# The one-hot of first keys, made in two steps by GpSimd and VectorE

### What does this kernel compute?

```python
def _L0_ffn_ref(x, w_q, keys, expert_down, expert_up, norm_w):
    ...
    sim1 = jnp.einsum('bthd,hkd->bthk', q[..., 0, :], keys[:, :, 0, :])
    sim2 = jnp.einsum('bthd,hkd->bthk', q[..., 1, :], keys[:, :, 1, :])
    s1, i1 = jax.lax.top_k(sim1, K)
    s2, i2 = jax.lax.top_k(sim2, K)
    all_idx = (i1[..., :, None] * NKEYS + i2[..., None, :]).reshape(b, t, H, K * K)
    all_sc = (s1[..., :, None] + s2[..., None, :]).reshape(b, t, H, K * K)
    fs, pk = jax.lax.top_k(all_sc, K)
    fi = jnp.take_along_axis(all_idx, pk, axis=-1)
    wd = expert_down[fi]
    wu = expert_up[fi]
    hidden = jax.nn.gelu(jnp.einsum('btd,bthkd->bthk', xn, wd), approximate=False)
    hidden = hidden * jax.nn.relu(fs)
    return jnp.einsum('bthk,bthkd->btd', hidden, wu)

x = x + _L0_attn_ref(xn, ...) + _L0_ffn_ref(xn, ...)
xn = _layernorm(x, axis=-1)
x = x + _L1_attn_ref(xn, ...) + _L1_ffn_ref(xn, ...)
```

### Which lines change?

GpSimd subtracts 0 to 31 from firstT into chosenT, waiting for firstT and for TensorE's reads of the round before; VectorE waits for GpSimd's semaphore and replaces each element of chosenT by whether it is zero. The place of the compare in VectorE's order is as before.

```diff
+            def body(f, m_, a, q):
+                if m_ is None:
+                    return
+                pool.wait_ge(s.l0_first, m_ + 1)
+                if m_:
+                    pool.wait_ge(s.l0_coef_ps, m_ * 2)
+                pool.tensor_tensor(chosenT[:].rearrange("p (t a) -> p t a", a=NKEYS), bc(firstT[:], 2, NKEYS),
+                                   bc(cst[:, C_IOTAST:C_IOTAST + NKEYS], 1, P), ALU.subtract).then_inc(s.l0_diff, 1)
+
+            rounds(pool, body)
             pool.wait_ge(s.zeroed, 16 * NZ)
...
                 if i is None:
                     return
-                v.wait_ge(s.l0_first, i + 1)
-                if i:
-                    v.wait_ge(s.l0_coef_ps, i * 2)
-                tt(chosenT[:].rearrange("p (t a) -> p t a", a=NKEYS), bc(firstT[:], 2, NKEYS),
-                   bc(cst[:, C_IOTAST:C_IOTAST + NKEYS], 1, P), ALU.is_equal).then_inc(s.l0_chosen, 1)
+                v.wait_ge(s.l0_diff, i + 1)
+                ts(chosenT[:], chosenT[:], 0.0, None, ALU.is_equal).then_inc(s.l0_chosen, 1)
```

### What does the profiler show before the change?

One profiled execution on the slowest core, in us unless ns is written; L12 is line 12 of the kernel. 1 busy time (PEld: TensorE's weight loads), 2 busy tenths in 40 slices (PEclk: granted clock), 3 DMA queues, 4 the chain that ended last, 5 costly groups with the idle time before them and its releaser, 6 DMA issues. The chain is left out here.

```text
span 1214.3 us, 52597 instructions
## 1 busy us (share of the span) xinstructions
PE 966.8 (80%) x23048; PEld 709.1 (58%) x23048; DVE 890.9 (73%) x3407; ACT 513.0 (42%) x1108; POOL 97.3 (8%) x86
## 2 busy tenths in 40 slices
PE   0566878888798888898898988898989887647995
PEld 0445656566666566666575666666666656214995
DVE  2284878788889888979797979797979864352563
ACT  0222334535354545444444545353627270413552
POOL 2000000000000000000000000000000000054775
PEclk9967888989999999989999999999999998656998
DMA  9200000000000000000000000000000000611442
GB/s 270 75 2 2 8 3 8 8 9 7 9 6 10 7 9 8 8 7 9 8 8 8 9 7 9 8 9 8 8 8 8 8 8 8 213 43 55 62 58 24
DMA packets 34949, 31.55 MB, mean 26 GB/s; under 512 B 4768, under 2 KB 29888, under 8 KB 34592
## 3 DMA queue, kind: packets, MB, share of 16 engines
q1 hardware_dynamic: 24976, 16.87, 4.8%
q0 software_dynamic: 7456, 9.46, 4.1%
q10 hardware_dynamic: 2288, 1.85, 0.5%
HBM read 16.75 MB, written 11.48 MB: 23 GB/s over the span
## 5 line engine op out<-in xcount | busy, mean ns | idle before, releaser
L832 ACT ACTIVATE nmT<-banks 128x256 bf16<-128x256 bf16 x16 | 6.2, 384 | 367.5 <-PE banks L468 367.5
L699 PE MATMUL banks<-up,hid 32*64 32x128 f32 x4096 | 136.3, 294 | 25.0 <-DVE hid L1243 23.8
L1329 DVE TENSOR_REDUCE smax<-banks 128x6 f32<-128x768 f32 x128 | 119.4, 952 | 43.6 <-PE banks L458 43.4
L699 PEld LDWEIGHTS banks<-up,hid 32*64 32x64 f32 x4096 | 131.3, 148 | 27.9 <-issue 27.7
L657 PE MATMUL banks<-cst,scored 128*64 128x128 f32 x2048 | 140.6, 284 | 8.4 <-ACT scoredT L832 6.1
L657 PEld LDWEIGHTS banks<-cst,scored 128*64 128x64 f32 x2048 | 113.2, 140 | 39.3 <-issue 27.5
L679 PE MATMUL banks<-scoredT,chosenT 64*32 64x32 f32 x8192 | 97.5, 202 | 47.0 <-issue 44.7
L998 ACT ACTIVATE pT<-banks 128x768 f32<-128x768 f32 x128 | 103.5, 808 | 49.4 <-PE banks L488 48.7
L679 PEld LDWEIGHTS banks<-scoredT,chosenT 64*32 64x32 f32 x8192 | 85.7, 113 | 61.4 <-issue 58.2
L365 POOL DMA_INDIRECT xsorted<-scoredT,dest_u x31 | 29.8, 961 | 1065.9 <-DVE dest_u L1400 1056.8
L1222 DVE SCALAR_TENSOR_TENSOR scored<-scored,tau 128x256 f32<-128x256 f32 x256 | 104.0, 478 | 0.0
(11 more groups left out here) (192 smaller groups left out, 1737.0 us busy)
## 6 DMA issues: line engine op xcount, KB each, us to landing
xs<-xsorted SPq DMA_DIRECT2D x39, 65.0 KB, 1.9
xsorted<-hid POOLq DMA_DIRECT2D x5, 455.0 KB, 12.5
up<-in_L_ffn_expert_up POOLq DMA_DIRECT2D x4, 512.0 KB, 12.3
xn1rows<-xn SPq DMA_DIRECT2D x16, 128.0 KB, 1.8
out_dram<-xall SPq DMA_DIRECT2D x16, 128.0 KB, 2.6
scored<-in_L_ffn_w SPq DMA_DIRECT2D x1, 2048.0 KB, 9.6
xall<-in_L_attn_hidden_states SPq DMA_DIRECT2D x3, 640.0 KB, 28.7
QT<-nmT SPq DMA_DIRECT2D x96, 4.0 KB
```

Of the source, the lines that this page charges most:

```text
L699: ins = mm(bank[4 + r][r % 2 * GROUP:(r % 2 + 1) * GROUP, 0:D], hid[r * NKEYS:(r + 1) * NKEYS, c, k * GROUP:(k + 1) * GROUP], up[r * NKEYS ...
L832: return act.activation(o, i_, ACT.Copy)
L1329: v.reduce_max(smax3[:, lo:hi + 1:hi - lo], banks[:, b:b + 2, 0:384].rearrange("p e (n k) -> p e n k", n=3), axis=AX_X).then_inc(s.l1_max, 1)
```

### How fast was the old version?

| | before |
|---|---|
| median of 3 runs | 1229.07 us (1224.54 to 1235.34) |
| the profiled execution | 1216.07 us, span 1214.3 us |
| PE busy | 966.8 us, 80% |
| DVE busy | 890.9 us, 73% |
| ACT busy | 513.0 us, 42% |
| POOL busy | 97.3 us, 8%, x86 |
| the compare into chosenT on DVE | 70.7 us, x16 |

### What was expected?

VectorE was taken to bound the kernel, TensorE hardly less busy. A loss of 7.9 us less a gain of 2.2 made 5.7 a round, 91 us (94 with the skill's figure); predicted 1314 us, 1255 to 1368 in 8 of 10 cases.

### What happened to the run time?

The edit cost 5.0% of the run time.

| | before | after |
|---|---|---|
| median | 1226.8 us (1219.9 to 1235.34, 4 runs) | 1288.55 us (1285.05 to 1294.81, 4 runs) |
| ratio to before | | 1.0505, 95% interval 1.0425 to 1.0585 |
| the profiled execution | 1216.07 us | 1294.81 us |
| DVE busy | 890.9 us | 954.3 us |
| POOL busy | 97.3 us, x86 | 213.3 us, x102 |

The kernel is slower by 61.75 us in the medians, on the mean 3.9 us for each of the 16 rounds.

The account below looks back on a forecast made before the run.

Parts of the forecast that it names:

- That VectorE would stand from the rot instruction until GpSimd ends: VectorE, from its first instruction with two SBUF inputs: loses 7.9 us, 5.7 net a round, 91 in all; 6 in 10.
- The length of GpSimd's instruction: Subtraction on GpSimd: one to two and a half times VectorE's 4.42 us, likeliest twice, 8.8 us, ending at about 635.7.
- The 1314 us put on record: Whole kernel: predicted time, 1255 to 1368 us in 8 of 10 cases; slower by over 1% given 0.93.
- The compare at 2.2 us: VectorE's compare with one input: estimated 2.2 us for 4096 elements, in place of the two-input compare's 4.42 us a round.
- A round, put at about 57 us: Whole kernel: one round takes about 57 us, and there are 16.
- The wait of 4.4 us for GpSimd's result: VectorE before its compare: waits 4.4 us for GpSimd's subtraction, loses 2.2 us net a round, 35 us over the rounds.
- That a saving on VectorE of 2.2 us a round is worth 35 us: VectorE's own work: the one-input compare takes 2.2 us off each round, 35 us in all.
- a GpSimd that disturbs nothing: Rival, GpSimd's subtraction: takes 4.4 us, done by 631.2, 2.2 us a round saved, 1194 us; faster by over 1%: 0.03.
- little slack absorbs a delay: After the compare: little absorbs the loss, since kv_sb is done at 643.58 and TensorE uses it at 643.87.

### Why was the prediction right in its main step, and which steps missed?

**The main cause.** GpSimd's subtraction, which reads SBUF for 7.1 us a round, halts VectorE at its first instruction with two SBUF inputs. That is an instruction of the rotary step (its tile is rot), 0.29 us long before; it takes 6.28 us in a common round and some 6 us in 15 of 16, and ends 0.16 us after GpSimd. With the subtraction alone added to the kernel before, its result used by nobody, the time rose from 1230.89 to 1320.43 us; with a fill that reads nothing in its place in the changed kernel it was 1227.95 us. With half the subtraction the halts shrank by 52.5 us and the time by 52.4. The whole change went from 1226.8 to 1288.55 us.

**That VectorE would stand from the rot instruction until GpSimd ends** was forecast with 6 chances in 10, though no row of before had the two engines together. It held to the instruction in 15 of 16 rounds; in the first, VectorE stood at an earlier and tiny one. The Trainium skill, SBUF — State Buffer, section Who interferes with whom, says that an instruction of VectorE with two SBUF inputs contends with one of GpSimd that reads SBUF, and not with one that only writes it. The trace agrees on both: 6.28 us beside the subtraction, 0.29 us beside the fill.

**The length of GpSimd's instruction** was the mis-sized term: 8.8 us assumed, twice VectorE's own time, and 7.10 us measured. The halt was therefore forecast as 7.9 us and was 5.99. The sum with the measured numbers is 5.99 - 2.13 = 3.86 us a round, 61.8 us in 16 rounds, against 61.75 us between the medians; forecast were 5.7 and 91. The 1314 us put on record are 85 above the kernel before, less than this sum, and no step leads from one to the other. The agreement is closer than the runs, which spread over 10 us, can bear out. The Trainium skill, GPSIMD Engine Reference, Performance versus the Vector engine, has 4497 ns for 2048 elements, an estimate of 9.0 us here; this trace has 7.10 us for 4096, and 3.64 us for 2048 in a round with half of it subtracted. The measurement decides.

**The compare at 2.2 us** came out at 2.29 us, from 4.42. A round, put at about 57 us, lasts 60 in the kernel before (the mean distance of its compares); the sum doesn't use it.

**The wait of 4.4 us for GpSimd's result**, the other route to a slower kernel, never arose: the halt itself delayed VectorE's compare until 3.3 us after GpSimd's end, and the idle time before the compare is 0.0.

**That a saving on VectorE of 2.2 us a round is worth 35 us** is true only beside the halt. There VectorE comes last, and TensorE's projection even waits for it (23.3 us in 14 waits); the changed kernel is 31.9 us faster than the one with the subtraction alone. Without the halt, the cheaper compare alone took 1223.62 us against 1230.89, not the 35 us less that was given for a GpSimd that disturbs nothing (1194 us), since VectorE then waits 1.68 us in a common round for a product of TensorE, which is itself busy 9.88 of 10 us there. The forecast had read that little slack absorbs a delay, which was so: 89.5 us of the 95.8 us of halt (16 x 5.99) arrived in the time. It had taken for granted that little absorbs a gain.

### What carries over to other kernels?

Before a step goes to GpSimd, look at what VectorE executes in the same microseconds: instructions with two SBUF inputs stop while GpSimd reads SBUF, so GpSimd's time is then not beside VectorE's but in it, and 7.1 us of it bought a saving of 2.13 us here. Such a halt appears in a trace as a longer instruction on an unchanged line, not as a wait; compare means by line, and look for twins of one shape with different means. Where two engines are near balance, as here, a delay on one can pass through nearly whole (89.5 of 95.8 us) while a saving ends at the other engine (some 5 to 7 of 34 us); each direction needs its own row.

### What did the runs show of the hardware beyond that?

A tiny instruction with one input can be halted too, and then also by a fill. In the first round of the changed kernel, ahead of the rot instruction, on GpSimd and VectorE:

```profile
76.83 7.69 POOL L367 TENSOR_TENSOR chosenT<-firstT,cst 128x4096 f32<-128x4096 f32 x1 [64.22 <-ACT firstT L842]
77.49 0.48 DVE L1113 BATCH_NORM_STATS2 st<-xall 128x6 f32<-128x128 f32 x2
...
78.29 6.26 DVE L1120 TENSOR_SCALAR sv<-mv 128x2 f32<-128x2 f32 x1
```

and with the fill in place of the subtraction:

```profile
77.17 3.51 POOL L367 MEMSET chosenT<- 128x4096 f32 x1 [63.54 <-ACT firstT L841]
...
78.37 2.33 DVE L1119 TENSOR_SCALAR sv<-mv 128x2 f32<-128x2 f32 x1
```

Two elements per partition took 6.26 us, and 2.33 us beside the fill, to within 0.1 us of GpSimd's end both times; before, the same line's instructions took 0.17 us. One input doesn't decide it: the two statistics instructions of xall, with one SBUF input too, ran beside the subtraction in 0.48 us, as in the kernel before. The Trainium skill, SBUF — State Buffer, Who interferes with whom, counts tensor_scalar among the operations that can take the shared port pair in a two-port mode. That this instruction was in such a mode is not shown; the trace shows the halt alone.

The halt seems to go the other way too. In the second round of the changed kernel VectorE's run of two-input instructions had begun when GpSimd's started:

```profile
148.74 3.25 DVE L1232 SCALAR_TENSOR_TENSOR scored<-scored,tau 128x256 f32<-128x256 f32 x8
...
150.45 8.49 POOL L367 TENSOR_TENSOR chosenT<-firstT,cst 128x4096 f32<-128x4096 f32 x1 [65.93 <-ACT firstT L842]
```

GpSimd ended at 158.94, and 7.1 us before that is 151.84, close to the end of VectorE's run at 151.99: it took 1.4 us more than in the later rounds, which is consistent with standing until that run was through. The same round shows the same in the kernel with the subtraction alone (8.85 us, later 7.09) and in the one with half of it (5.40 us, later 3.64). The fill, which reads nothing, took its usual 3.52 us beside the same run. No run was made for this alone.
